# A graph network's output bias, in every second round, added by GpSimd instead of TensorE, and one VectorE sum moved up

**Profile.** One profiled execution on the slowest core, in us unless ns is written; L12 is line 12 of the kernel. 1 busy time (PEld: TensorE's weight loads), 2 busy tenths in 40 slices (PEclk: granted clock), 3 DMA queues, 4 the chain that ended last, 5 costly groups with the idle time before them and its releaser, 6 DMA issues.

```text
span 2295.8 us, 38028 instructions
## 1 busy us (share of the span) xinstructions
PE 2227.2 (97%) x11187; PEld 1447.2 (63%) x11187; DVE 1945.0 (85%) x7317; ACT 1602.4 (70%) x3093; POOL 1841.3 (80%) x1478
## 2 busy tenths in 40 slices
PE   5899999999999999999999999999989999999997
PEld 3666666666666666666666666666655555555554
DVE  7898999999999999999999999999867676676663
ACT  4887888888888888888888888888853333334332
POOL 7688888888888878887888888888656888888786
PEclk8999999999999999999999999999999999999999
DMA  5565555665665655565565555555544444444441
GB/s 168 130 172 142 166 153 166 170 171 148 184 171 142 176 167 161 161 172 168 144 184 170 145 173 166 159 162 168 139 142 142 132 138 138 138 135 126 132 141 59
DMA packets 185516, 351.17 MB, mean 153 GB/s; under 512 B 37785, under 2 KB 90791, under 8 KB 185310
## 3 DMA queue, kind: packets, MB, share of 16 engines
q1 hardware_dynamic: 131102, 245.61, 32.4%
q0 software_dynamic: 51744, 101.48, 20.8%
q10 hardware_dynamic: 2464, 1.64, 0.2%
HBM read 220.91 MB, written 129.25 MB: 153 GB/s over the span
## 4 chain that ended last, share of the span: by engine, by line
PE 73%; POOL 13%; issue 6%; DVE 4%; DMA 2%; ACT 1%; POOLq 0%; SPq 0%; ACTq 0%; DVEq 0%
PE psD L377 15%; PE psV L355 14%; PE psU L355 14%; PE psD L368 7%; PE psT L350 7%; POOL out L1032 4%; POOL room L1028 4%; PE psD L355 3%; PE psD L374 2%; PE psV L523 2%; PE psV L377 2%; DVE an_stats L736 2%; PE psU L368 2%; PE psU L350 2%; PE psV L524 2%
## 5 line engine op out<-in xcount | busy, mean ns | idle before, releaser
L576 ACT ACTIVATE room<-room,an_shift,an_rstd 128x128 f32<-128x128 f32 x1568 | 623.2, 483 | 8.9 <-DVE an_shift L755 6.3
L736 DVE BATCH_NORM_STATS2 an_stats<-room 128x6 f32<-128x128 f32 x2352 | 481.9, 278 | 6.6 <-DMA room<-x 3.2
L377 PE MATMUL psD<-W2bs,room 128*128 128x128 f32 x3136 | 402.2, 282 | 0.0
L377 PEld LDWEIGHTS psD<-W2bs,room 128*128 128x128 f32 x3136 | 364.9, 192 | 44.4 <-issue 44.4
L1032 POOL DMA_INDIRECT row_map_scratch<-edge_row,rowidx x196 | 307.1, 1567 | 59.7 <-issue 59.7
L1028 POOL DMA_INDIRECT src_row<-row_map_scratch,srcc x196 | 297.2, 1516 | 59.7 <-issue 59.4
L350 PEld LDWEIGHTS psT<-ident,room 128*128 128x128 f32 x1960 | 229.3, 142 | 124.7 <-issue 111.6
L1042 POOL TENSOR_TENSOR room<-room,free_b 128x1024 f32<-128x1024 f32 x98 | 232.3, 2370 | 60.1 <-issue 44.1
L350 PE MATMUL psT<-ident,room 128*128 128x128 f32 x1960 | 256.9, 274 | 22.9 <-ACT room L576 21.0
L566 ACT ACTIVATE room<-psT 128x1024 f32<-128x1024 f32 (+1 forms) x294 | 251.8, 875 | 10.9 <-PE psT L350 10.8
L1032 POOL DMA_INDIRECT out<-room,rowidx x196 | 205.9, 1050 | 58.2 <-issue 51.9
(11 more groups left out here) (127 smaller groups left out, 3933.7 us busy)
## 6 DMA issues: line engine op xcount, KB each, us to landing
room<-x SPq DMA_DIRECT2D x98, 512.0 KB, 5.8
room<-x POOLq DMA_DIRECT2D x98, 512.0 KB, 6.5
x_scratch<-room SPq DMA_DIRECT2D x98, 512.0 KB, 4.2
out<-room SPq DMA_DIRECT2D x98, 512.0 KB, 7.0
a_room<-edge_attr_T SPq DMA_DIRECT2D x49, 256.0 KB, 3.3
a_same<-same_scratch SPq DMA_DIRECT2D x49, 256.0 KB, 3.2
x_scratch<-a_room SPq DMA_DIRECT2D x49, 256.0 KB
room<-x_scratch SPq DMA_DIRECT2D x49, 256.0 KB, 3.5
```

The costliest lines, as they stand in the source:

```text
L377: last = pe.matmul(tile(ps, j), tile(part, j), weights[:, h, :], start=False, stop=(h == len(parts) - 1 and j == first + TILES - 1))
L576: last = act.activation(tile(dst, j), tile(src, j), func, bias=an.shift[r][:, c:c + 1], scale=an.rstd[r][:, c:c + 1])
L736: last = dve.bn_stats(norms.stats[b % 2][:, first + j, :], tile(src, j))
```

**Starting point.**

| | before |
|---|---|
| time, median of 3 (lowest to highest) | 2298.51 us (2298.45 to 2301.4) |
| profiled execution, time | 2297.68 us |
| profiled execution, span | 2295.8 us |
| TensorE (PE) busy | 2227.2 us, 97% |
| TensorE's granted clock, mean | 0.992 |
| VectorE (DVE) busy | 1945.0 us, 85% |
| ScalarE (ACT) busy | 1602.4 us, 70% |
| GpSimd (POOL) busy | 1841.3 us, 80% |
| chain that ended last, by engine | PE 73%, POOL 13%, issue 6%, DVE 4%, DMA 2%, ACT 1% |

**Task.**

```python
h = relu(layernorm(x))
messages = relu([h[src], h[dst], edge_attr] @ msg_W1 + msg_b1) @ msg_W2 + msg_b2
agg = segment_sum(messages, dst)
t = h + relu([h, agg] @ upd_W1 + upd_b1) @ upd_W2 + upd_b2
x1 = x + (layernorm(t) * ln_gamma + ln_beta)

h = relu(layernorm(x1))
m = relu([h[src], edge_attr] @ W1a + b1a) @ W1b + b1b
agg = segment_sum(m, dst) / max(count, 1)
out = x1 + relu([h, agg, u] @ W2a + b2a) @ W2b + b2b
```

**Change tried.** In pairs with an odd number, the second output half is made without the bias matmul. GpSimd adds b2b to the second half of that pair's x1 in place, after x1 has been stored and ScalarE has read it, and VectorE's output sum waits for that. And in rounds that have an affine, VectorE's sum of the first output half (`output_sum(s - 4, 0)`) no longer comes after the affines and the scan of the edges, but between the fourth and the fifth of the second eight affine operations (with `between`).

```diff
--- before.py
+++ after.py
@@ -170,7 +170,7 @@
         W = sems("folded", "pe dve rows_in")
         bias_in, bias_chain, bias_rows_in = map(sem, ("bias_in", "bias_chain", "bias_rows_in"))
         S = sems("batch", "stats link var sd norms")
-        N = sems("n", "xn hb hT_ps hT u_ps uT d_ps t z zb x1n h1T_ps h1T v0_ps v1_ps v0T v1T o_ps out")
+        N = sems("n", "xn hb hT_ps hT u_ps uT d_ps t z zb xb x1n h1T_ps h1T v0_ps v1_ps v0T v1T o_ps out")
         n_x_in, n_x1_in, n_x1_stored = (slot_sems(f"n_{w}", 4) for w in ("x_in", "x1_in", "x1_stored"))
         n_out_stored = slot_sems("n_out_stored", 2)
         A = sems("a", "xsn xdn sd_ps sdT m_ps mT sum u_ps uT o_ps t z zb new")
@@ -203,6 +203,10 @@
 
         def edge(e):
             return 0 <= e < EG
+
+        def bias_in_x1(p, half_):
+
+            return half_ == 1 and p % 2 == 1
 
         def node_rows(t, p):
             first = min(p * PAIR, n_nodes - PAIR)
@@ -379,7 +383,10 @@
                 return last
 
             def output_half(p, half_):
-                biased_rows_product(psD, B2B, [n_v0T[p % 2], n_v1T[p % 2]], W2bs, TILES * half_).then_inc(N["o_ps"], 1)
+                if bias_in_x1(p, half_):
+                    rows_product(psD, [n_v0T[p % 2], n_v1T[p % 2]], W2bs, TILES * half_, TILES).then_inc(N["o_ps"], 1)
+                else:
+                    biased_rows_product(psD, B2B, [n_v0T[p % 2], n_v1T[p % 2]], W2bs, TILES * half_).then_inc(N["o_ps"], 1)
 
             def fold_first():
                 pe.wait_ge(edge_w_in, 32)
@@ -755,21 +762,30 @@
                 return dve.scalar_tensor_tensor(out=norms.shift[r][:, :], in0=norms.mean[r][:, :], scalar=-1.0,
                                                 in1=norms.rstd[r][:, :], op0=ALU.mult, op1=ALU.mult)
 
-            def affine(b, first, n, t, dst, z, z_done, zb):
+            def affine(b, first, n, t, dst, z, z_done, zb, between=None):
 
                 r = b % 2
-                for j in range(n):
+
+                def centred(j):
                     c = first + j
-                    last = dve.scalar_tensor_tensor(out=tile(t, j), in0=tile(t, j), scalar=an.mean[r][:, c:c + 1],
-                                                    in1=gamma_b, op0=ALU.subtract, op1=ALU.mult)
+                    op = dve.scalar_tensor_tensor(out=tile(t, j), in0=tile(t, j), scalar=an.mean[r][:, c:c + 1],
+                                                  in1=gamma_b, op0=ALU.subtract, op1=ALU.mult)
                     if j % TILES == TILES - 1:
-                        last.then_inc(z, 1)
-                for j in range(n):
+                        op.then_inc(z, 1)
+
+                def scaled(j):
                     c = first + j
                     if j % TILES == 0:
                         dve.wait_ge(z, z_done - (n - 1 - j) // TILES)
-                    last = dve.scalar_tensor_tensor(out=tile(dst, j), in0=tile(t, j), scalar=an.rstd[r][:, c:c + 1],
+                    return dve.scalar_tensor_tensor(out=tile(dst, j), in0=tile(t, j), scalar=an.rstd[r][:, c:c + 1],
                                                     in1=beta_b, op0=ALU.mult, op1=ALU.add)
+
+                for j in range(n):
+                    centred(j)
+                for j in range(n):
+                    if j == n - TILES and between:
+                        between()
+                    last = scaled(j)
                 last.then_inc(zb, 1)
 
             def scan(e):
@@ -797,7 +813,11 @@
                 dve.tensor_tensor(a_t[:, :], a_xdn[e % 2][:, :], o_ps, ALU.add).then_inc(A["t"], 1)
 
             def output_sum(p, half_):
+                if half_ == 0 and pair(p - 2):
+                    dve.wait_ge(n_out_stored[p % 2], landed(p - 2, 2))
                 dve.wait_ge(N["o_ps"], 2 * p + half_ + 1)
+                if bias_in_x1(p, half_):
+                    dve.wait_ge(N["xb"], (p + 1) // 2)
                 part = slice(half_ * GROUP, (half_ + 1) * GROUP)
                 out_sum = dve.tensor_tensor(n_out[p % 2][:, part], psD[:, part], n_x1[p % 4][:, part], ALU.add)
                 if half_:
@@ -927,7 +947,8 @@
                     if pair(p - 4):
                         dve.wait_ge(n_x1_stored[p % 4], landed(p - 4, 4))
                         dve.wait_ge(N["out"], p - 4 + 1)
-                    affine(p, T, PAIR_TILES, n_t[p % 2], n_x1[p % 4], N["z"], 2 * (p + 1), N["zb"])
+                    affine(p, T, PAIR_TILES, n_t[p % 2], n_x1[p % 4], N["z"], 2 * (p + 1), N["zb"],
+                           between=(lambda: output_sum(s - 4, 0)) if pair(s - 4) else None)
                 e = k - 1
                 if even and edge(e) and e < LAST:
                     scan(e)
@@ -943,9 +964,8 @@
                     variances(an, s % 2, S["link"], s + 3).then_inc(S["var"], 1)
                 p = s - 4
                 if pair(p):
-                    if pair(p - 2):
-                        dve.wait_ge(n_out_stored[p % 2], landed(p - 2, 2))
-                    output_sum(p, 0)
+                    if not pair(s - 1):
+                        output_sum(p, 0)
                     if even or not edge(k + 1):
                         output_sum(p, 1)
                 e = k + 1
@@ -1064,6 +1084,11 @@
                         pool.wait_ge(free_in, 16)
                     pool.wait_ge(N["hT_ps"], p + 1)
                     add_row(n_xn[p % 2], upd_b2_b, PAIR_TILES).then_inc(N["hb"], 1)
+                p = s - 3
+                if pair(p) and bias_in_x1(p, 1):
+                    pool.wait_ge(n_x1_stored[p % 4], landed(p, 4))
+                    pool.wait_ge(N["x1n"], p + 1)
+                    add_row(n_x1[p % 4][:, GROUP:PAIR], b2b_b, TILES).then_inc(N["xb"], 1)
                 e = k - 2
                 if not even and edge(e) and e < LAST - 1:
                     add_edge_x(e)
```

**After the run.** New time over old: 1.0022, so close to no change.

The changed kernel took 2303.41 us (median of 11 runs, 2299.06 to 2308.02), the kernel before 2298.45 us on the same chips (11 runs, 2295.83 to 2306.34). The ratio is 1.0022, with a 95% interval of 1.0013 to 1.003: slower by 0.2%, where a gain of 0.5% was forecast. TensorE did get less work (2227.2 us busy before), and the span became longer (2295.8 us before).

A forecast was written before the change was run, and what follows sets the result against it. The prediction took TensorE, busy for 97% of the span, as the bound. From 2298.5 us it took 15.7 us for the removed matmuls and added 3 us for a few new waits: 2286 us, range 2278 to 2310 us.

The forecast's parts named there:

- the bound of every round: Where the change acts, TensorE bounds the kernel, busy 97% of the span; VectorE waits for it 79.6 us in 86 waits.
- the sum 49 x 0.32 = 15.7 us: TensorE's bias matmul ahead of the second output half, removed in one round of each of 49 periods, saves 0.32 us each.
- only about 0.15 us ahead of TensorE: In the window shown, VectorE without its 0.96 us wait for source rows would lead by about 0.15 us: little margin.
- the strongest way to a slower kernel: Even rounds' gathers, 2.0 us later, make TensorE wait about 1 us per period: 2331 us; slower by over 0.2%: chance 0.22.
- The moved sum: VectorE's first output sum, 0.68 us, precedes the last four affine operations; VectorE's total work and, without waits, second-sum finish unchanged.

**Why the prediction was wrong.**

**What was said of the bound was half right.** The prediction called TensorE the bound of every round, from its 97% of busy time and VectorE's waits for it. In the odd rounds that is so. In the even rounds TensorE was level with two other engines. Ahead of each first-layer product into psD it needs ScalarE's norm of the destination rows (transposed into psU), and it needs VectorE's second output sum, which frees psD. Counted from the product into psU, the norm ended at 5.19 us, VectorE's sum at 5.54 us, and TensorE's own work brought it to the product at 5.77 us. With the sum as the only tie the product started at 5.69 us, which left 0.08 us to win, and with the norm in the way, as in the changed kernel, at 5.76 us, which left nearly nothing.

**The step that failed is the sum 49 x 0.32 = 15.7 us.** It credited the removed matmul in full, in each of the 49 periods, and this is why no gain came. Its size was not too high: TensorE reached the next transposes 0.52 us earlier. But of that nothing arrived: the period (two rounds) was 33.66 us before and 33.65 us after, and a new wait of 0.29 us for ScalarE's norm stood behind the matmul that was gone. The prediction itself wrote that VectorE would be only about 0.15 us ahead of TensorE, and did not draw the conclusion that no more than 0.15 us could then be won. Shown by runs: with one tile of ScalarE's norm left out of the changed kernel the wait moved to VectorE's sum and the period was still 33.65 us; with two of VectorE's statistics left out as well it fell to 33.27 us and the ratio to 0.9955; and with the bias matmul removed in the odd rounds instead, for the even pairs, where no other engine was that close, the period fell to 33.18 us and the kernel took 2277.47 us against 2299.01, ratio 0.9908.

**Why the kernel even became slower was not in the prediction at all: the last phase, behind the rounds, began later.** The prediction looked at one round and multiplied. The changed kernel's last GpSimd addition waits for ScalarE's last norm and stands ahead of the gathers of the last phase, so that these start at 1707.92 instead of 1699.96 us. TensorE waited 4.89 instead of 1.89 us, its granted clock fell from 1.00 to 0.50, that is from 2.4 to 1.2 GHz, and the last phase began 45.18 us behind the last period's product into psV instead of 39.80: 5.4 us, where the medians differ by 5.0. Of these, 2.1 us are the later end of TensorE's wait and 3.3 us the stretch behind it, most of it at half the clock. With the last pair's bias left on TensorE the gathers began in time, the wait ended as early as before, and the ratio was 1.0008 instead of 1.0022; but the clock still fell, and the stretch was as long. So the addition ahead of the gathers is shown as the cause of the first part. The second is mostly the clock's, and what let it fall without that addition is open. The Trainium skill ("TensorE: Matmul & The Clock Gate", section "HAM oscillation — how this bites in real kernels") says that a wait of TensorE for data can throttle it again, so that the work behind the wait starts cold; the trace agrees, with eight transposes at 2.05 us behind the wait and 1.04 us elsewhere.

**What was feared did not happen.** The gathers of source rows that start 2 us later were named as the strongest way to a slower kernel. They did start 1.9 us later, but VectorE waited for them 7 times and 2.5 us in all between 200 and 1700 us, 3 times and 2.9 us before.

**The moved sum was taken as neutral, and is not.** VectorE's first output sum, moved in among the affine operations with every bias left on TensorE, makes the kernel faster, 2294.25 us against 2297.85, ratio 0.9979, though its median period is 33.71 us. So the additions on GpSimd, and the shorter TensorE program with them, cost more than the 5 us by which the change as a whole is slower. Between the two profiled executions, with and without them, it is 2302.6 - 2292.7 = 9.9 us: 5.5 us at the start of the last phase, 0.6 us in the 41 periods from the seventh on, 4.4 us in the first six periods, and -0.5 us in the rest. The part of the first six periods differs from trace to trace (210.8 to 215.2 us for six periods in the traces of the kernel before, the changed one, and those with the sum alone, with the even pairs, and with one or two pairs left on TensorE), so it is no firm number, and its cause was not isolated.

**What stays open.** With the last two odd pairs' bias on TensorE the last phase still began 3.6 us later than before in the trace, the clock fallen, although GpSimd's program behind the last period's product into psV is that of the kernel with the sum moved alone, in which it began at 39.66 us and the clock did not fall. The rows came 0.8 us later than in that one, and TensorE's waits of 0.61 and 1.82 us were enough for the fall, where one wait of 1.89 us before was not. A small delay went with a loss of some 3.7 us here; what made the small delay is not shown.

**What to carry to other kernels.**

Before crediting an instruction that is removed from the busiest engine, list for the next join behind it when each of its inputs is ready: the gain is no more than the smallest margin, and a busy share of 97% says nothing of it. In a loop of two different rounds, the same removal can be worth all or nothing, so put it where no other engine is level. And follow each added in-order instruction to the end of its queue: the last one, which costs nothing in the loop, can hold up what comes after the loop.

**What the runs showed of the hardware.**

- GpSimd's DMA issues can take two to four times as long beside VectorE's work. In most odd rounds of the kernel before one took 4.2 us and in most even rounds one took 2.6 us, where others took 1.0; with one VectorE sum that reads PSUM moved in among the affine operations, and nothing else changed, nearly all took about 1.0 us. In the changed kernel, with the same moved sum and GpSimd's additions, issues of 1.3 to 2.5 us came back, so the place of the sum alone doesn't settle it. No run isolates which of VectorE's operations does it, or which start of the issues. The Trainium skill ("SBUF — State Buffer", section "SBUF: two separate sides") says that a VectorE operation with two SBUF inputs contends with GpSimd operations that read SBUF, for a port that one of them holds. The traces fit it in part: the long issue begins with the second eight affine operations, which have two SBUF inputs, but issues beside the first eight, which have two as well, took 1.0 us.
- At the start of the last phase TensorE's granted clock fell from 1.00 to 0.50 (from 2.4 to 1.2 GHz) around one wait of 2.77 us, and around waits of 0.61 and 1.82 us with 0.63 us of work between them, and, in the kernel before, did not fall at one of 1.89 us in the same place. Sixteen products of 128x128 took 3.78 us instead of 2.05 in the low state.
- A bias matmul of 0.39 us between fp32 products was worth 0.51 to 0.52 us of TensorE's time (3.68 instead of 4.19 us in odd rounds, 3.50 instead of 4.02 in even ones), more than the 0.32 us between its start and the next one's.
